# A cross-attention and feed-forward block: layer-norm rows turned in jobs of two tiles, their 32 by 32 blocks placed by the stores

## What was changed

- z is no longer stored and loaded in blocks. A job is two tiles (six jobs in stage c, tiles 0 to 11), or one tile (four jobs, one in each of the first four steps of stage d). VectorE normalizes a job's rows and at once turns each 32 by 32 block in place of its rows, and four stores for each tile put the blocks where they belong, in pieces of 128 bytes. The later load of turned z is four transfers where it was one.
- x1 + beta goes from GpSimd to VectorE, right behind the addition that gives x1; the load of the next x stands ahead of the store of x1 + beta.
- For the first weights, the low parts of operands 2, 7 and 3 are VectorE's (GpSimd keeps 4); for z, operand 2 also goes to VectorE. Those of 7 and 3 stand in the first step of stage d.
- The gates' product, its transpose and its results are used two products later.

```diff
-        Z_JOBS = [(0, (0, 1, 2, 3)), (1, (0, 1, 2, 3)), (2, (0, 1, 2, 3)), (3, (0, 1)), (3, (2, 3))]
+        Z_JOBS = [(2 * i, 2 * i + 1) for i in range(6)] + [(12 + i,) for i in range(4)]
+        Z_EARLY = 6
...
-        def z_blocks_in(e, hb):
...
-            for i in range(4):
-                for g in range(4):
-                    e.dma_start(z_blocks(hb)[32 * g:32 * g + 32, i, :].rearrange("p (u j) -> p u j", j=32),
-                                rows[4 * h + i, g]).then_inc(z_bk[h], 16)
...
+        def z_turn(e, j):
+            e.wait_ge(*past(z_dn, j + 1))
+            z_stored(e, j - 2 if j < Z_EARLY else j - 1)
+            for t in range(len(Z_JOBS[j])):
+                for h in range(2):
+                    hs = slice(h * NB, (h + 1) * NB)
+                    e.transpose(z_turned(j)[:, t, hs], z_rows(j)[:, t, hs]).then_inc(z_tn, 1)
...
         def z_out(e, j):
...
+            for t, n in enumerate(Z_JOBS[j]):
+                b, s0 = n // ST, n % ST * P
+                to = zt_d[32 * b:32 * b + 32, :].rearrange("j (u s) -> j u s", s=S)
+                for a in range(4):
+                    e.dma_start(to[:, :, s0 + 32 * a:s0 + 32 * a + 32],
+                                z_turned(j)[32 * a:32 * a + 32, t, :].rearrange("j (u i) -> j u i", i=32)).then_inc(z_tr[2 if j >= Z_EARLY else j % 2], 16)
...
         def c_pool(e):
             for n in range(1, B * ST):
                 c_units_lo(e, n, range(4) if n > 1 else (2, 3))
-                xb_add(e, n - 1)
-            xb_add(e, LAST_C)
...
                 e.tensor_tensor(XR, PS[:, c_bank0(n):c_bank0(n) + 2, :].rearrange("p b n -> p (b n)"), XR, ALU.add).then_inc(cc_x1, 1)
+                xb_add(e, n)
...
+                if n >= 3 and n % 2 == 1:
+                    z_norm(e, (n - 3) // 2)
+                    z_turn(e, (n - 3) // 2)
...
-        W_LO_V, W_LO_G = ([5, 1, 6], [5, 1, 6, 2, 7]), ([7, 2, 3, 4], [3, 4])
+        W_LO_V, W_LO_G = ([5, 1, 6, 2, 7, 3], [5, 1, 6, 2, 7]), ([4], [3, 4])
...
-            return slot_bank(NP * (it + 1) + 1)
+            return slot_bank(NP * (it + 1) + 2)
...
                 if it == 0:
-                    for i in range(4):
-                        z_turn(e, 4, i)
-                if it == 3:
-                    for i in range(4):
-                        z_turn(e, 6, i)
+                    z_lo(e, 0, 7)
+                    w_lo_op(e, 0, 7)
+                if it == NF5:
+                    z_lo(e, 1, 7)
...
                 h12(it)
+                if it < 4:
+                    z_norm(e, Z_EARLY + it)
+                    z_turn(e, Z_EARLY + it)
                 add_1(it)
```

More of the change, by code:

```diff
@@ L54, in xattn_ffn_kernel @@
     w_d = dram("fold_scratch", (L, D))
-    z_d = dram("z_scratch", (B * S, D))
-    zt_d = dram("z_turned_scratch", (B * P, D // P * S))
+    zt_d = dram("z_turned_scratch", (B * 32, 32 * S))
     xb_d = dram("x1_beta_scratch", (B * S, D))
@@ L1291, in xb_store @@
             e.dma_start(xb_d[n * P:(n + 1) * P, :], xb_tiles(n)[1]).then_inc(cc_xs, 16)
-        Z_JOBS = [(0, (0, 1, 2, 3)), (1, (0, 1, 2, 3)), (2, (0, 1, 2, 3)), (3, (0, 1)), (3, (2, 3))]
[L1296 to L1304, removed]
+        Z_JOBS = [(2 * i, 2 * i + 1) for i in range(6)] + [(12 + i,) for i in range(4)]
+        Z_EARLY = 6
+        Z_LINKS = [3 * len(ts) + 6 for ts in Z_JOBS]
+        Z_TURNS = [2 * len(ts) for ts in Z_JOBS]
+        z_ld, z_ch, z_sq, z_dn, z_tn = (sem(f"z_{n}") for n in ("x1_loaded", "chain", "sqrt", "normalized", "turned"))
@@ L1306, in z_rows @@
+        z_tr = [sem(f"z_turned_stored{r}") for r in range(3)]
         def z_rows(j):
-            b, ts = Z_JOBS[j]
-            to = (plain(2 * SLOT, 2 * SLOT), plain(4 * SLOT, 2 * SLOT), SF[:, 6 * D:10 * D])[j] if j < 3 else SF[:, D:3 * D]
+            to = (plain(8 * D, SLOT), plain(10 * D, SLOT))[j % 2] if j < Z_EARLY else SF[:, D:2 * D]
             return to.rearrange("p (t d) -> p t d", d=D)
[L1311 to L1319, removed]
-        def z_load(e, j):
[L1322 to L1328, removed]
+        def z_turned(j):
+            to = (plain((4 if j < 4 else 36) * D, SLOT), plain((6 if j < 4 else 38) * D, SLOT))[j % 2] if j < Z_EARLY else SF[:, 2 * D:3 * D]
+            return to.rearrange("p (t d) -> p t d", d=D)
@@ L1330, in z_norm @@
+        def z_load(e, j):
+            ts = Z_JOBS[j]
+            e.wait_ge(*past(cc_st, 16 * (ts[-1] + 1)))
+            if j >= 2:
+                e.wait_ge(*past(z_tn, sum(Z_TURNS[:j - 1] if j < Z_EARLY else Z_TURNS[:j])))
+            e.dma_start(z_rows(j), x1_d[ts[0] * P:(ts[-1] + 1) * P, :].rearrange("(t p) d -> p t d", p=P)).then_inc(z_ld, 16)
         def z_norm(e, j):
-            xn, nt = z_rows(j), len(Z_JOBS[j][1])
+            xn, nt = z_rows(j), len(Z_JOBS[j])
             n = [sum(Z_LINKS[:j])]
@@ L1358, in z_root @@
         def z_root(e, j):
-            nt = len(Z_JOBS[j][1])
+            nt = len(Z_JOBS[j])
             e.wait_ge(*past(z_ch, sum(Z_LINKS[:j]) + 3 * nt + 2))
             e.activation(rt[:, 0:nt], rec[:, 0:nt], ACT.Sqrt).then_inc(z_sq, 1)
-        def z_out(e, j):
[L1364 to L1367, removed]
@@ new lines, in z_stored @@
+        def z_stored(e, j):
+            if j >= Z_EARLY:
+                e.wait_ge(*past(z_tr[2], 64 * (j - Z_EARLY + 1)))
+            elif j >= 0:
+                e.wait_ge(*past(z_tr[j % 2], 128 * (j // 2 + 1)))
+        def z_out(e, j):
+            e.wait_ge(*past(z_tn, sum(Z_TURNS[:j + 1])))
+            for t, n in enumerate(Z_JOBS[j]):
[4 more added lines that the diff above has]
+                                z_turned(j)[32 * a:32 * a + 32, t, :].rearrange("j (u i) -> j u i", i=32)).then_inc(z_tr[2 if j >= Z_EARLY else j % 2], 16)
@@ L1504, in tiles @@
                     e.sem_inc(idle, 1)
+                    e.wait_ge(*past(cc_xb, n))
+                    c_load_x(e, n)
                     xb_store(e, n - 1)
-                    c_load_x(e, n)
                     if n == XB_MOVES:
@@ L1540, in c_act @@
                     f_expert_hi(e)
-                if n in (6, 10, 14):
-                    z_root(e, (n - 6) // 4)
+                if n >= 5 and n % 2 == 1:
+                    z_root(e, (n - 5) // 2)
                 if n:
                     c_units_hi(e, n, (0, 1))
[L1545 to L1548, removed]
+                if n >= 4 and n % 2 == 0:
+                    z_load(e, (n - 4) // 2)
                 if n:
                     c_units_hi(e, n, (2, 3))
-                if n in (7, 11):
-                    z_blocks_in(e, 2 * ((n - 7) // 4) + 1)
                 if b == FB:
@@ L1558, in c_act @@
                     f_evac(e, NQ - 1)
[L1559 to L1562, removed]
+                if n >= 5 and n % 2 == 1:
+                    z_out(e, (n - 5) // 2)
             z_hi(e, 0, 1)
@@ L1621, in c_dve @@
             z_sum(e, 0, 6)
+            z_lo(e, 0, 1)
+            z_sum(e, 0, 7)
             w_sum_op(e, 0, 6)
             w_lo_op(e, 0, 5)
-            z_lo(e, 0, 1)
-            z_sum(e, 0, 7)
             w_sum_op(e, 0, 7)
@@ L1631, in c_dve @@
             w_sum_op(e, 0, 3)
[L1632 to L1635, removed]
+            for p in (6, 2):
+                z_lo(e, 0, p)
+                w_lo_op(e, 0, p)
         ORDER = [1, 5, 6, 2, 7, 3, 4]
@@ L1707, in xattn_ffn_kernel @@
         GC = 7
-        Z_SUMS, Z_HI, Z_LO_V, Z_LO_G = [5, 6, 7, 4], [1, 6, 5, 7, 2, 3, 4], [1, 5, 6, 7, 3], [2, 4]
+        Z_SUMS, Z_HI = [5, 6, 7, 4], ([1, 5, 6, 2, 7, 3, 4], [1, 6, 5, 7, 2, 3, 4])
+        Z_LO = ([1, 5, 6, 2, 7, 3], [1, 5, 6, 2, 7, 3])
         W_SUMS, W_HI = [5, 6, 7, 3], [1, 5, 6, 2, 7, 3, 4]
-        W_LO_V, W_LO_G = ([5, 1, 6], [5, 1, 6, 2, 7]), ([7, 2, 3, 4], [3, 4])
+        W_LO_V, W_LO_G = ([5, 1, 6, 2, 7, 3], [5, 1, 6, 2, 7]), ([4], [3, 4])
         SUM = {"u": 1, "u+p5": 2, "c11": 3, "u+p7": 4, "c22": 5, "c12": 6, "c21": 7}
@@ L1777, in z_done @@
         def z_done(e, q, p):
-            if p in Z_LO_V:
-                e.wait_ge(*past(zlo_v, q * len(Z_LO_V) + Z_LO_V.index(p) + 1))
+            if p in Z_LO[q]:
+                e.wait_ge(*past(zlo_v, q * len(Z_LO[0]) + Z_LO[q].index(p) + 1))
             else:
-                e.wait_ge(*past(zlo_g, 2 * (q * len(Z_LO_G) + Z_LO_G.index(p) + 1)))
+                e.wait_ge(*past(zlo_g, 2 * q + 2))
         def w_done(e, g, p):
@@ L1787, in w_done, with zt_load @@
                 e.wait_ge(*past(wlo_g, (len(W_LO_G[0]) + (g - 1) * len(W_LO_G[1]) if g else 0) + W_LO_G[g > 0].index(p) + 1))
-        def zt_half(b, h):
-            return zt_d[b * P:(b + 1) * P, h * SLOT:(h + 1) * SLOT]
+        def zt_load(e, to, b, h, signal):
+            src = zt_d[32 * b:32 * b + 32, :].rearrange("j (k g s) -> j g k s", g=4, s=S)
+            for g in range(4):
+                e.dma_start(to[32 * g:32 * g + 32, :].rearrange("j (k s) -> j k s", s=S), src[:, g, h * HK:(h + 1) * HK, :]).then_inc(signal, 16)
         def z_load_op(e, q, p):
@@ L1795, in z_load_op @@
```

(101 more changed lines are left out.)

3 lines of the change are left out of this document (removed).

## The program it belongs to

```python
# x: (4, 512, 1024), ctx: (4, 64, 1024), all fp32
x = x + xattn(layernorm(x), ctx, Wq, Wk, Wv, Wo)        # ends in out @ Wo.T
z = layernorm(x)                                        # no gamma, no beta
h = relu(z @ up_w) ** 2                                 # 1024 -> 2048
shared = h @ down_w
gate = sum(top_k(z @ gate_w, 2))                        # per row
routed = ((z @ fc1_w) @ expert_w * gate) @ fc2_w
x = x + layernorm_affine(shared + routed, ln_gamma, ln_beta)
```

## The kernel as it stood

| | before |
|---|---|
| median of three runs | 2112.26 us |
| profiled execution, own time / span | 2117.24 us / 2115.4 us |
| PE (TensorE matmul) busy | 2000.1 us, 95% |
| DVE (VectorE) busy | 1176.8 us, 56% |
| ACT (ScalarE) busy | 796.3 us, 38% |
| POOL (GpSimd) busy | 862.1 us, 41% |
| mean granted TensorE clock | 0.975 |
| DMA packets under 512 B / all | 148896 / 353916 |
| HBM read / written | 239.89 / 133.19 MB |

### One profiled run, no edit

The page is one execution under the profiler, slowest core; times in us unless marked ns, Lnnn a source line. Parts: engine busy times, 40 slices in busy tenths (PEclk is TensorE's granted clock), DMA queues, the critical chain, the costliest instruction groups (busy, mean ns, idle before and its releaser), DMA issues. The chain is left out here.

```text
span 2115.4 us, 28460 instructions
## 1 busy us (share of the span) xinstructions
PE 2000.1 (95%) x9068; PEld 1658.9 (78%) x9068; DVE 1176.8 (56%) x1638; ACT 796.3 (38%) x1241; POOL 862.1 (41%) x616
## 2 busy tenths in 40 slices
PE   8999999999999999999999886997899999999996
PEld 7888888888888888877877664785777878888885
DVE  4231312178888888811312455776977754445798
ACT  5021211167777777731110132322443334333221
POOL 2533030157777777654222343101211135455452
PEclk9999999999999999999999998998999999999998
DMA  6843433635655565444677857557444586674755
GB/s 198 265 152 139 168 118 102 174 87 146 162 153 149 149 162 148 103 145 160 215 227 228 274 187 198 179 150 227 181 144 155 184 263 209 190 239 148 254 177 175
DMA packets 353916, 374.60 MB, mean 177 GB/s; under 512 B 148896, under 2 KB 247200, under 8 KB 351392
## 3 DMA queue, kind: packets, MB, share of 16 engines
q1 hardware_dynamic: 285504, 309.85, 46.1%
q10 hardware_dynamic: 68320, 63.58, 11.0%
HBM read 239.89 MB, written 133.19 MB: 176 GB/s over the span
## 5 line engine op out<-in xcount | busy, mean ns | idle before, releaser
L140 PE MATMUL psum<-operands 128*128 128x512 f32 (+3 forms) x2728 | 1063.3, 390 | 83.4 <-POOL operands L1534 29.2
L141 PE MATMUL psum<-operands 128*128 128x512 f32 (+3 forms) x2728 | 1058.3, 388 | 0.0
L142 PE MATMUL psum<-operands 128*128 128x512 f32 (+3 forms) x2728 | 1054.7, 387 | 0.0
L140 PEld LDWEIGHTS psum<-operands 128*128 128x128 f32 (+1 forms) x2728 | 520.3, 191 | 184.2 <-issue 47.0
L142 PEld LDWEIGHTS psum<-operands 128*128 128x128 f32 (+1 forms) x2728 | 520.1, 191 | 102.0
L141 PEld LDWEIGHTS psum<-operands 128*128 128x128 f32 (+1 forms) x2728 | 521.4, 191 | 90.2
L2430 POOL TENSOR_TENSOR operands<-operands 128x640 fp32r<-128x640 f32 x112 | 196.9, 1771 | 205.5 <-ACT operands L2426 205.4
L1184 DVE TENSOR_REDUCE small<-psum 128x1 fp32r<-128x576 f32 x256 | 192.8, 753 | 90.1 <-PE psum L1010 89.9
L1907 POOL TENSOR_TENSOR operands<-plain,operands 128x1024 fp32r<-128x1024 f32 x20 | 55.8, 2794 | 308.8 <-ACT operands L1897 308.8
L927 POOL TENSOR_TENSOR operands<-staging,operands 128x512 fp32r<-128x512 f32 x128 | 164.4, 1292 | 30.2 <-ACT operands L1104 21.4
L2426 ACT ACTIVATE operands<-operands 128x640 fp32r<-128x640 f32 x112 | 80.8, 735 | 200.4 <-DMA operands<-h_operand_scratch 200.4
(11 more groups left out here) (148 smaller groups left out, 1837.8 us busy)
## 6 DMA issues: line engine op xcount, KB each, us to landing
h_operand_scratch<-staging SPq DMA_DIRECT2D x70, 512.0 KB, 3.0
operands<-h_operand_scratch SPq DMA_DIRECT2D x112, 320.0 KB, 4.3
plain<-in_down_w SPq DMA_DIRECT2D x29, 512.0 KB, 6.2
plain<-in_up_w SPq DMA_DIRECT2D x28, 512.0 KB, 5.0
operands<-recip_scratch SPq DMA_DIRECT2D x64, 192.0 KB, 3.9
o_scratch<-staging SPq DMA_DIRECT2D x64, 192.0 KB, 4.9
operands<-o_scratch SPq DMA_DIRECT2D x64, 192.0 KB, 4.4
operands<-q_hi_scratch ACTq DMA_DIRECT2D x14, 768.0 KB, 5.9
```

The lines of the kernel that those rows point to most:

```text
L140: e.matmul(o, lh, rh, start=first, stop=False)
L141: e.matmul(o, lh, rl, start=False, stop=False)
L142: return e.matmul(o, ll, rh, start=False, stop=last)
```

## Measured

Run time went down by 2.6%.

The changed kernel takes 2057.97 us (median of four runs, 2057.34 to 2060.03) where the kernel before takes 2112.64 us (2112.09 to 2118.85, the first three of which are the runs named above). The ratio is 0.9736, with a 95% interval of 0.9717 to 0.9756: 54.7 us faster.

A forecast was written before the change was run, and what follows sets the result against it. The prediction took TensorE to bound the kernel, with time to win where it stands still or runs slowly in stage c and early stage d. Terms 17 + 10 + 8 + 5 + 12 = 52 us gave 2060 us, range 2022 to 2096 us.

The forecast's parts named there:

- VectorE waits for blocks of z in front of step 4: 17 us: Slice from 1440 us: removing the load VectorE awaits 8.77 us wins 14 us, plus 3 us for slow clock running on.
- GpSimd's 13.19 us addition at the last tile holds back the first low parts: 10 us: Slice from 1260 us: x1 + beta delays low parts behind it on GpSimd; both are short on VectorE, winning 10 us.
- Waits for blocks in the first steps, and the gates: 8 us: Steps 0 and 1 of stage d: removing waits for z blocks and asking early for the gates wins 8 us.
- Better order of low parts at the second pair: 5 us: Second pair of batches, from 1520 us: low parts in better order win 5 of the 10.2 us lost.
- Stage c: 12 us, because z crosses memory one round trip less: Stage c: TensorE waits 29.2 us for attention output's low parts, loads competing with full queues; one less z round trip wins 12 us.
- strongest way to a loss: Stage c: slow 128-byte stores delay loads, VectorE late: 35 us lost, half the gain kept, 2121 us; chance of slower 0.07.

## Review

### Why the prediction was right, and where it was wrong

The prediction was 2060 us with a range of 2022 to 2096 us; 2057.97 us was measured. The steps named here are compared by the start of the same matmul in two traces. The gain, 52 us predicted and 54.7 us measured, is TensorE standing still less in front of operands that other engines made late, as forecast. The main cause is three parts of similar weight. Moving x1 + beta from GpSimd to VectorE is worth 18 us (17.9 us alone, 18.5 us when taken back out of the changed kernel). The new path of z is worth 17 to 19 us (17.2 us alone; the kernel with all but it took 2075.89 us, 17.9 us more than the changed kernel by the medians and 19 by the ratios to the kernel before). The new low parts and gates together have the rest, about 17 us (all but the z path gained 34.7 us, x1 + beta alone 17.9). But one of the five terms of the forecast was put to the wrong cause, and three were off in size.

- *VectorE waits for blocks of z in front of step 4: 17 us.* The mechanism is shown. The changed kernel gains 12.1 us in step 4, the kernel with the z path alone 11.9 us, and the kernel with all but it 0.5 us. The size was 5 us too large: late in this step of the changed kernel TensorE waits 2.1 us for VectorE, which had stood 6.21 us in front of the load of turned z, and the granted clock of that slice is 0.91. The kernel before had a wait of 5.03 us for the same load, and TensorE no gap there.
- *GpSimd's 13.19 us addition at the last tile holds back the first low parts: 10 us.* Step 0 gained 14.4 us, of which 5.7 go with the addition put back on GpSimd and 5.4 with the low parts put back. The addition is long because VectorE is busy: with the addition kept on GpSimd it took 15.47 us and ended 2.25 us behind VectorE's unbroken run; what stood behind it there was ScalarE's copy of the first product, which started as it ended. The Trainium skill, page "SBUF — State Buffer", section "Who interferes with whom", says that a VectorE instruction with two inputs in SBUF contends with a GpSimd instruction that reads SBUF, and that the pair of ports they share is an exclusive lock. The trace agrees, with the addition held back through a whole run of such instructions.
- *Waits for blocks in the first steps, and the gates: 8 us.* Steps 1 to 3 gained 14.6 us. In step 1 every kernel with the later gates gained 8.6 us, the one with the z path alone 4.8 us and the one with x1 + beta alone 0.4 us. The gates' waits of 6.47 and 2.39 us stood in the trace before and are gone; the z path alone already brought the two down from 8.9 to 2.3 us. They were counted too low, and a spell of lower granted clock went with them (0.83 on average in the slice from 1320 us).
- *Better order of low parts at the second pair: 5 us.* It gained 6.2 us. The kernel with all but the z path gained 10.5 us in this step, the kernel with the z path alone lost 4.4 us, and with the low parts alone put back TensorE's work fell 10.8 us behind the changed kernel. So the low parts are worth more than was counted, and the z path takes some of it back.
- *Stage c: 12 us, because z crosses memory one round trip less.* This step failed. Stage d did start 12.1 us earlier, but that the size came out is luck: with the z path alone it started 0.7 us earlier, with x1 + beta alone on VectorE 12.8 us. The prediction had seen TensorE wait 29.2 us for low parts of the attention output and the transfer engines full, and joined the two. The link was another one: SyncE's queue held the next loads behind GpSimd's addition, and that behind the fourth low part. With the addition back on GpSimd behind that low part, stage d started 15.4 us later than in the changed kernel; with it on GpSimd one place earlier, stage d started 11.9 us ahead of the kernel before, against 12.1 us in the changed kernel. A wait for the fourth low part alone in SyncE's queue, without the addition, cost nothing (2056.50 us).

By these leads the five terms came to 12.1, 14.4, 14.6, 6.2 and 12.1 us where 17, 10, 8, 5 and 12 us were forecast (59.4 us in all between these two executions, of which that of the kernel before was 4.6 us above its median). The sum is close because the misses have both signs.

The z path's zero in stage c is itself a balance. Against the kernel with all but it, the changed kernel loses 11 us up to the fold product of tile 4 and 6.6 us in tile 15, and gains 17 between. The losses are the two new waits on VectorE: for the root of the first rows (8.29 us, with TensorE idle 9.0 us), which ScalarE makes late because it waits 7.81 us for a weight in front of it, and for the stores of z (15.19 us, TensorE idle 5.6 us). The prediction had neither: it asked which waits the change takes out of VectorE's program, and not which it puts in.

The prediction's strongest way to a loss, slow stores and a late VectorE (2121 us), came true in part: these are the waits just told, and they did not reach the gain. What stays open is how much of the z path's worth, the 17 us between tiles 4 and 15 above all, is bytes, and how much is that ScalarE no longer issues the loads of blocks: with 8.4 MB more read and written the kernel took 2074.71 us, but that copy also stood in front of the stores of z in its queue.

### What to carry to other kernels

A small operation's cost is set by what stands in front of it and behind it in the programs of three engines, not by its length: 2.39 us of GpSimd cost 15 us of stage c in one place and nothing one place earlier. Before a saving in transfers is credited, look at which queue the late loads stand in and what its engine waited for ahead of them. When work moves to another engine in order, ask also what it waits for there: two waits of 8.29 and 15.19 us came with this change, and took back nearly all that its z path won in stage c.

### What the runs showed of the hardware

A GpSimd addition of 128 x 1024 fp32 took 2.39 us when VectorE was quiet, and 13.19 and 15.47 us when VectorE ran two-input operations back to back; there it did not get its turn between two of them. It isn't always so. In step 5 of the kernel with the z path alone both went on at a slower pace, two low parts on GpSimd in 7.85 us (4.65 us in step 0 of the kernel before) and four VectorE operations of 128 x 1024 in 9.16 us (4.87 us in most steps), and TensorE then waited 8.4 us for a low part. Which of the two happens when, no run shows.

```profile
1481.88 7.85 POOL L1826 TENSOR_TENSOR operands<-plain,operands 128x1024 fp32r<-128x1024 f32 x2 [32.30 <-DVE plain L1793]
```

```profile
1484.05 9.16 DVE L2178 TENSOR_TENSOR staging<-staging 128x1024 f32<-128x1024 f32 x4
```

Eight stores of 128-byte pieces, 128 KB each, kept ScalarE's queue for 10.06 and 12.79 us. ScalarE's timeline in the changed kernel:

```profile
1103.14 10.06 ACTq L1370 DMA_DIRECT2D z_turned_scratch<-plain  x8
1113.25 0.53 ACT L1502 ACTIVATE operands<-operands 128x384 fp32r<-128x384 f32 x1 [9.59 <-issue]
...
1135.68 12.79 ACTq L1370 DMA_DIRECT2D z_turned_scratch<-plain  x8
1148.52 0.53 ACT L1502 ACTIVATE operands<-operands 128x384 fp32r<-128x384 f32 x1 [12.32 <-issue]
```

That is 1.3 to 1.6 us for each store, during which the engine does nothing else; the high parts of the attention output wait 9.59 and 12.32 us behind it. In both rows SyncE's queue was issuing too (its four loads of the attention output, from 1105.55 and from 1139.25 us). Where it issued nothing until 1147.92 us, in the kernel with x1 + beta back on GpSimd, the same eight stores took 0.7 us each; that this is the reason was not tested.

```profile
1142.79 5.75 ACTq L1370 DMA_DIRECT2D z_turned_scratch<-plain  x8
```
